# Transformer block on one core: other places, inside a token tile's 24 steps, for the turns of the values, for the norm of the next tile and for the exponential's table

## Chip, core and metric

The kernel is one program on one core of a Trainium2 chip. The metric is the time of the whole program on the device, in microseconds (us). TensorE is called PE below, VectorE DVE, ScalarE ACT, GpSimd POOL; SP is the engine that issues the DMAs.

## What is computed

For 2048 rows `x` (4 batches of 512) of width 1024:

```python
xn = layernorm(x)
q, k, v = (xn @ Wq.T + bq), (xn @ Wk.T + bk), (xn @ Wv.T + bv)   # 32 heads of 32
scores = einsum('bshd,bsgd->bshg', q, k) / sqrt(32)   # heads h against heads g, within one token
scores = where(scores > 0.001, scores, -inf)
attn = softmax(scores)                                # over g
ctx = einsum('bshg,bsgd->bshd', attn, v)
h = silu(xn @ Wg.T) * (xn @ Wu.T)                     # Wg, Wu, Wd: int4 times a scale per group
out = x + (ctx @ Wo.T + bo) + h @ Wd.T
```

The attention is between the 32 heads of one token, so each token has a 32 by 32 matrix of scores and no token looks at another.

## The kernel before

Numbers are kept as pairs of fp16 parts, a high one and a residual, and each product takes three matmuls (high by high, low by high, high by low).

**Stages.** The profile shows four. An opening (until about 79 us of the span) turns the weights and projects tile 0 meanwhile. Then 16 tiles of 128 tokens: `tile_2(i)` for i = 1 to 15 projects tile i and does the attention of tile i-1, and `tile_2(16)` does the attention of the last one beside the output projection. Tiles 2 to 14 are a loop. From about 803 us on the output projection ends and the gate, up and down products of the feed forward part follow; nothing of that is touched.

**One tile.** `tile_2` has 24 steps, s = 0 to 23, on each engine. In a step PE runs 6 matmuls 128x512 of the projections of tile i (`project`, L499); four steps make a unit, 6 units are q, k and v (units 0 and 1 are q, 2 and 3 are k, 4 and 5 are v). After the matmuls of a step PE runs what the table `STEPS` names for it, always a group of 8 matmuls 128x128:

- S0 to S3: `scores` of tile i-1 (L529). ACT copies each from PSUM with 4 instructions (`scores_out`, L784).
- T4 to T7: `batch`, turns of the values of tile i-1 (L513); R0 to R3: turns of the queries of tile i (L513). Both alternate between two PSUM banks: even numbers are copied out by ACT (L774, semaphore `batch_out_act`), odd ones by DVE (L999, `batch_out_dve`), and a turn waits until the turn two before it, T6 before R0 included, has been copied out. T4 also waits for the residual of unit 5 and R0 for that of unit 1 (`unit_lo`, by POOL).
- V0 to V3: `head_products` of tile i-1 (L546), copied out by ACT (L807), their residual by DVE (L1028).
- X: no matmul; the split of the normalised x of tile i+1 into its parts, high by ACT (L756), residual by DVE (L975).

**Beside the table** each engine has further work at steps given by constants. A unit, done at the end of step 3, 7, 11 and so on, is copied by DVE (L992), then its high part by ACT (L768, 2 instructions) and its residual by POOL (L1174). The softmax of tile i-1 is a chain: `softmax_shift` at SHIFT_AT (DVE L1006 and L1010, needs all four S copies), `exponentials` at EXP_AT (ACT L790), `softmax_mask` at MASK_AT (DVE L1014, L1017), `softmax_divide` at DIVIDE_AT (DVE L1021, L1023), then at P_AT the split of the result, high by ACT (`prob_hi`, L798, 8 instructions), residual by POOL (L1174). The norm of tile i+1 is another: `layer_stats` at STATS_AT (DVE L959 to L964), `root` at ROOT_AT (ACT L750), `layer_norm` at NORM_AT (DVE L968, L970), then X.

**Order within a step.** Every engine runs its instructions in program order. On ACT a step's `STEPS` entries come first, then root, exponentials and prob_hi, then the unit's high part; on DVE the unit's copy comes first, then the entries, then stats, norm, shift, mask and divide.

**The tables of ACT.** Sqrt and Exp need different tables, Copy runs with either. The compiler puts an ACT_TABLE_LOAD ahead of an instruction whose table isn't there: in the loop one before the Sqrt (L750) and one before the Exp (L790).

**SP** issues for a tile, in this order: the load of x of tile i+1, four stores of contexts, the turn of x of tile i+1 (`turn_x`, a transposing DMA, waits for X), four turns of the probabilities, the store of the turned x, the turn of the keys (waits for unit 3).

Of the kernel before, what the change touches and what calls it, by code (L numbers as in the profile page):

```python
# [33 lines left out]
ACT = mybir.ActivationFunctionType  # L34
# [7 lines left out]
def build(nc, x_in, Wq, bq, Wk, bk, Wv, bv, Wo, bo, gate_q, gate_s, up_q, up_s, down_q, down_s, out):  # L42
# [9 lines left out]
    TT = T // P  # L52
# [16 lines left out]
    with ExitStack() as whole:  # L69
        def sem(name):  # L70
            return whole.enter_context(nc.semaphore(name))

        def sb(stack, name, shape, dt):
            return stack.enter_context(nc.sbuf_tensor(name, shape, dt))


        ident32 = sb(whole, "ident32", [P, P], F32)
# [5 lines left out]
        with ExitStack() as st:  # L83
# [7 lines left out]
            ln_small = sb(st, "ln_small", [P, 8], F32)  # L91
# [52 lines left out]
        const_ready = sem("const_ready")  # L144
# [69 lines left out]
        def anchor(eng):  # L214


            eng.sem_inc(anchors, 1)
# [7 lines left out]

        STEPS = [["S0"], ["S1"], ["S2"], ["S3"], ["X", "T4"], ["T5"], ["T6"], ["T7"], [], [], [], [], ["R0"], ["R1"],
                 ["R2"], ["R3"], [], ["V0"], ["V1"], ["V2"], ["V3"], [], [], []]
        QUARTERS = len(STEPS)  # L230

        STATS_AT, ROOT_AT, NORM_AT, SHIFT_AT, EXP_AT, MASK_AT, DIVIDE_AT, P_AT = 0, 2, 2, 3, 4, 5, 6, 8

        LAST_UNITS = (QUARTERS - 2) // 2

# [29 lines left out]
        def steps_of(i, s):  # L265

            for name in STEPS[s]:
                kind, n = name[0], int(name[1:] or 0)
# [20 lines left out]
        def projects(i):  # L289
            return not (isinstance(i, int) and i == TT)  # L290
# [446 lines left out]
        def _(act):  # L737
            run = nc.scalar.activation
# [9 lines left out]
            def root(i):  # L748
                act.wait_ge(ln_var, i + 1)
                run(ln_small[:, 3:4], ln_small[:, 2:3], ACT.Sqrt).then_inc(ln_std, 1)  # L750

            def x_part(i):
                act.wait_ge(xn_ready, i + 1)

                wait_pos(act, x_turned, i * 16)
                run(x_parts[:, HI, :], x_tile[:], ACT.Copy).then_inc(x_hi, 1)  # L756

            def unit_part(i, u):

                act.wait_ge(unit_copied, i * 6 + (u + 1))  # L760

                if u // 2 == K:
                    wait_pos(act, k_turned, i * 16)
                elif not isinstance(i, int) or i:
                    act.wait_ge(batch_done, i * 8 + (2 * (u // 2) - 4))
                dst, src = stack_view(u, HI), unit_view(u)
                for n in range(2):
                    last = run(dst[n], src, ACT.Copy)  # L768
                last.then_inc(unit_hi, 1)
# [55 lines left out]
            def tile_2(i):  # L825
                for s in range(QUARTERS):
# [23 lines left out]
                    if s % 4 == 3 and projects(i):  # L850
                        unit_part(i, s // 4)

            root(0)

            def first_quarter(s):
# [395 lines left out]
        def _(sp):  # L1251
# [16 lines left out]
            def load_x(i):  # L1268

                sp.wait_ge(x_lo, i)  # L1270
                sp.dma_start(x_tile[:], x_rows[bass.ds(i * P, P), :]).then_inc(x_loaded, 16)

            def xt_slot(i):
                return xt_tile[:, :, :].rearrange("p a b -> p (a b)")[:, bass.ds((i % 2) * (2 * KT * P), 2 * KT * P)]

            def turn_x(i):
                sp.wait_ge(x_lo, i + 1)
                anchor(sp)
                if not isinstance(i, int) or i > 1:

                    sp.wait_ge(xt_stored, i * 16 - 16)
                    anchor(sp)
                    sp.wait_ge(unit_done, i * 6 - 6)
                    anchor(sp)
                sp.dma_start_transpose(xt_slot(i).rearrange("p (n t) -> p n t", t=P),
                                       x_parts[:, :, :].rearrange("p a b -> p (a b)")).then_inc(x_turned, 16)

            def store_xt(i):
                sp.wait_ge(x_turned, i * 16 + 16)
                anchor(sp)  # L1290
                src = xt_slot(i)
                sp.dma_start(xt_dram.rearrange("t p a k c -> t p (a k c)")[bass.ds(i, 1), :, :]
                             .rearrange("t p c -> (t p) c"), src).then_inc(xt_stored, 16)
# [18 lines left out]
            def store_context(j):  # L1312
                sp.wait_ge(ctx_lo, j * 4 + 4)
                anchor(sp)
                tile = ctx_dram.rearrange("t p r a k g -> t p (r a k g)")[bass.ds(j, 1), :, :]\
                    .rearrange("t (b d) (r c) -> (t d) b r c", d=DH, r=TG)
                for r in range(TG):
                    sp.dma_start(tile[:, :, r, :], ctx_parts[r * DH:(r + 1) * DH, :, :, :, :]
                                 .rearrange("p b a k g -> p b (a k g)")).then_inc(ctx_stored, 16)
# [12 lines left out]
            def turn_probs(j, q):  # L1332

                sp.wait_ge(p_lo, j * 4 + (q + 1))
                if q == 0:
                    anchor(sp)
                    wait_pos(sp, pv_done, j * 4)
                anchor(sp)
                at = slice(8 * q, 8 * q + 8)
                sp.dma_start_transpose(probs_t[:, :].rearrange("p (g c) -> p g c", c=P)[:, at, :],  # L1340
                                       p_stack[:, at, :, :].rearrange("p g n h -> p (g n h)"))\
                    .then_inc(p_turned[q], 16)
# [6 lines left out]
            def load_wo(n):  # L1349
                if n >= 2:  # L1350
                    sp.wait_ge(wo_turned, 2 * (n - 1))
                sp.dma_start(wo_rows[:, n % 2, :], Wo[n * P:(n + 1) * P, :]).then_inc(wo_loaded[n % 2], 16)

            def tile_2(i):
                if not isinstance(i, int) or i + 1 < TT:
                    load_x(i + 1)
                if not isinstance(i, int) or i > 1:
                    store_context(i - 2)
                if not isinstance(i, int) or i + 1 < TT:
                    turn_x(i + 1)  # L1360
                if not projects(i):
                    for n in range(2, KT):
                        load_wo(n)
                for q in range(4):
                    turn_probs(i - 1, q)
                if not isinstance(i, int) or i + 1 < TT:
                    store_xt(i + 1)
                if projects(i):
                    turn_k(i)
                if not projects(i):  # L1370

                    sp.wait_ge(unit_done, 6 * TT)
                    load_context(1)
                if isinstance(i, int) and i == TT - 1:


                    sp.wait_ge(unit_done, 6 * (TT - 1) + 2)
                    load_wo(0)
                    load_wo(1)
                    sp.wait_ge(ctx_stored, 64 * 2 * CT)  # L1380
                    load_context(0)

            def first_tile():
                turn_x(1)
                turn_k(0)
                store_xt(1)

            walk(sp, first_tile, tile_2)
            store_context(TT - 1)

# [111 lines left out]
```

## Time and profile before

| | us |
|---|---|
| median of 3 runs | 2157.17 |
| lowest and highest | 2156.26, 2157.37 |
| the profiled execution: its own time | 2158.44 |
| its span in the trace | 2156.5 |
| opening, tile 0 and the weights | 0 to 79 |
| tiles 1 to 15 (PE's S0 of tile 1 to S0 of tile 16) | 79.86 to 721.93 |
| tile 16 and the rest | 721.93 to the end |

PE is busy for 2034.0 us of the span, DVE for 1581.5, POOL for 1348.5 and ACT for 1253.2. Of the 603 us from 118 to 721 PE is busy for 554.4, ACT for 415.4, DVE for 366.2 and POOL for 288.0. In a timeline a row is a run of equal instructions: start, duration, engine, line, operation, what it writes and reads, shapes and count; in brackets how long the engine was idle before it, and whose end released it. Ends of matmuls are modelled, so rows of PE overlap by some 0.16 us; distances are taken from start to start.

### The profile page before, as it was taken

How to read it: one execution, taken by the hardware profiler on the slowest of the kernel's cores; microseconds unless marked ns; L12 is line 12 of the kernel's file. 1: busy time of each engine (PE TensorE's matmuls, PEld its weight loads, DVE VectorE, ACT ScalarE, POOL GpSimd, SP SyncE). 2: the span in 40 equal slices, each digit the busy share in tenths (PEclk: the TensorE clock that was granted, in tenths of full speed). 3: DMA queues.
4: the chain of work that ended last, by engine and by line, in shares of the span. 5: the costliest groups of instructions: out<-in, count | busy, mean ns of one | idle time of the engine just before them, and what ended most of it. 6: DMA issues, size and time to landing. Idle time of an engine off the chain costs nothing. (4 is left out here: it accounts for less than half of the span.)

```text
span 2156.5 us, 36938 instructions
## 1 busy us (share of the span) xinstructions
PE 2034.0 (94%) x10880; PEld 973.1 (45%) x10880; DVE 1581.5 (73%) x1584; ACT 1253.2 (58%) x2017; POOL 1348.5 (63%) x769
## 2 busy tenths in 40 slices
PE   8899899989999899989999999999999999999996
PEld 5454445544554444424444444444444444444444
DVE  5565656565656420099999999899989998999897
ACT  4577666766676531226566665666566656565653
POOL 1344454445444200018888888888888888888886
PEclk9999999999999999999999999999999999999998
DMA  8354345444533536211122122112211221122118
GB/s 289 86 118 94 88 93 118 90 88 94 120 88 69 147 93 235 59 44 50 49 66 55 49 58 62 51 49 68 59 44 49 68 58 44 49 68 58 44 25 317
DMA packets 330006, 185.97 MB, mean 86 GB/s; under 512 B 269168, under 2 KB 306032, under 8 KB 329968
## 3 DMA queue, kind: packets, MB, share of 16 engines
q1 hardware_dynamic: 329968, 185.46, 33.0%
q8 instruction: 24, 0.39, 0.1%
q14 instruction: 14, 0.11, 0.0%
HBM read 96.29 MB, written 25.17 MB: 56 GB/s over the span
## 5 line engine op out<-in xcount | busy, mean ns | idle before, releaser
L644 PE MATMUL banks<-xt,lower 128*128 128x512 f16 x3584 | 861.7, 379 | 29.9 <-ACT lower L895 16.2
L1212 POOL TENSOR_TENSOR acc<-acc,lower 128x1024 f32<-128x1024 f32 x327 | 772.0, 2366 | 175.2 <-ACT lower L922 175.2
L922 ACT ACTIVATE lower<-banks,down_scale 128x512 f32<-128x512 f32 x654 | 413.8, 683 | 355.2 <-PE banks L669 263.6
L1099 DVE SCALAR_TENSOR_TENSOR lower<-banks,gate_scale,lower 128x1024 f32<-128x1024 f32 x392 | 479.2, 1277 | 146.2 <-PE banks L644 140.3
L644 PEld LDWEIGHTS banks<-xt,lower 128*128 128x128 f16 x3584 | 337.4, 98 | 486.5 <-DVE lower L1099 80.2
L499 PE MATMUL banks<-wt,xt_tile 128*128 128x512 f16 x2304 | 548.5, 383 | 4.2 <-ACT wt L743 2.6
L1099 DVE SCALAR_TENSOR_TENSOR lower<-banks,up_scale,lower 128x1024 f32<-128x1024 f32 x392 | 479.5, 1278 | 51.0 <-PE banks L644 44.9
L1174 POOL TENSOR_TENSOR stacks<-unit,stacks 128x512 f16<-128x512 f32 x192 | 247.0, 1307 | 375.9 <-ACT stacks L768 375.9
L669 PE MATMUL banks<-lower 128*128 (+1 forms) x1792 | 458.6, 380 | 4.6 <-DMA lower<-lower 4.4
L499 PEld LDWEIGHTS banks<-wt,xt_tile 128*128 (+1 forms) x2304 | 216.7, 99 | 220.1 <-issue 9.9
L669 PEld LDWEIGHTS banks<-lower 128*128 (+1 forms) x1792 | 175.4, 98 | 216.9 <-issue 17.1
L1218 POOL TENSOR_TENSOR lower<-lower 128x1024 f32<-128x1024 f32 x54 | 127.5, 2361 | 191.0 <-DVE lower L1099 191.0
L768 ACT ACTIVATE stacks<-unit 128x512 f16<-128x512 f32 x192 | 110.1, 621 | 131.6 <-DVE unit L992 128.8
L586 PE MATMUL banks<-lower 128*128 128x512 f16 x768 | 170.5, 382 | 3.4 <-ACT acc L820 2.6
L1028 DVE TENSOR_TENSOR ctx_parts<-banks,ctx_parts 32x256 f16<-32x256 f32 x256 | 107.4, 420 | 83.8 <-ACT ctx_parts L807 80.7
L1121 DVE SCALAR_TENSOR_TENSOR acc<-banks,down_scale,acc 128x1024 f32<-128x1024 f32 x106 | 135.6, 1279 | 22.3 <-PE banks L669 22.3
L999 DVE COPY turned<-banks 128x1024 f16<-128x1024 f16 x64 | 77.9, 1217 | 64.4 <-PE banks L513 64.4
L513 PE MATMUL banks<-ident,stacks 128*128 128x128 f16 x1024 | 80.3, 223 | 45.4 <-ACT turned L774 27.7
L807 ACT ACTIVATE ctx_parts<-banks 32x256 f16<-32x256 f32 x256 | 96.0, 375 | 45.1 <-PE banks L546 40.9
L1222 POOL TENSOR_TENSOR lower<-lower 128x1024 f32 (+1 forms) x54 | 115.5, 2139 | 2.1 <-ACT lower L909 2.1
L586 PEld LDWEIGHTS banks<-lower 128*128 128x128 f16 x768 | 74.8, 98 | 92.8 <-issue 6.5
L513 PEld LDWEIGHTS banks<-ident,stacks 128*128 128x128 f16 x1024 | 66.3, 100 | 86.9 <-ACT turned L774 34.8
(57 smaller groups left out, 1331.4 us busy)
## 6 DMA issues: line engine op xcount, KB each, us to landing
lower<-in_L_ffn_gate_q_dram SPq DMA_DIRECT2D x28, 512.0 KB, 3.6
lower<-in_L_ffn_up_q_dram SPq DMA_DIRECT2D x28, 512.0 KB, 4.4
lower<-in_L_ffn_down_q_dram SPq DMA_DIRECT2D x28, 512.0 KB, 3.9
x_tile<-in_L_attn_x_dram SPq DMA_DIRECT2D x16, 512.0 KB, 3.6
xt_scratch<-xt_tile SPq DMA_DIRECT2D x16, 512.0 KB, 2.8
ctx_scratch<-ctx_parts SPq DMA_DIRECT2D x64, 128.0 KB, 2.1
lower<-ctx_scratch SPq DMA_DIRECT2D x4, 2048.0 KB, 9.3
xt<-xt_scratch SPq DMA_DIRECT2D x4, 2048.0 KB, 15.6
```

The costliest lines, as they stand in the source:

```text
L499: last = mm(psum[:, u % 2, :], xt_tile[:, :, :].rearrange("p a b -> p (a b)")[:, bass.ds(at, P)], wt[:, u // 2, wp, k, (u % 2) * BANK:(u % ...
L513: last = turn(batch_bank(m)[:, n * P:(n + 1) * P], stacks[:, mat, 8 * (m % 4) + n, :], ident16[:])
L586: last = mm(psum[:, output_bank(n), :], wo_t[:, wp, k, ho * P:(ho + 1) * P], ctx_t[c % 2][:, :, cp, k, :], start=(k == 0 and m == 0), stop ...
L644: last = mm(psum[:, 2 * (slot % 3) + c, :], gu_t[:, mat, g, :], xt[:, (2 * half + c) * CT:(2 * half + c + 1) * CT, part, g, :], start=(par ...
L669: last = mm(psum[:, bank, :], weights[:, bass.ds((t % 2) * (KT * P) + ho * P, P)], h_flat[:, bass.ds(at, BANK)], start=(part == HI), stop= ...
L922: run(down_tmp[:, buffer, c * BANK:(c + 1) * BANK], psum[:, 6 + c, :], ACT.Copy, scale=scale)\
L1099: v.scalar_tensor_tensor(out=acc_of[:, half, :], in0=gu_pair(slot % 3), scalar=scale[:, :, :].rearrange("p t k -> p (t k)")[:, bass.ds(t * ...
L1121: v.scalar_tensor_tensor(out=acc[:, half, ho, :], in0=gu_pair(slot % 3), scalar=down_scale[:, :, :].rearrange("p h t -> p (h t)")[:, bass. ...
L1174: return g.tensor_tensor(dst, src, hi, ALU.subtract)
L1212: g.tensor_tensor(acc[:, half, ho, :], acc[:, half, ho, :], down_tmp[:, buffer, :], ALU.add).then_inc(down_added, 1)
L1218: g.tensor_tensor(h_sb[:, half, :], h_sb[:, half, :], u_acc[:, half, :], ALU.mult).then_inc(h_done, 1)
L1222: g.tensor_tensor(h_part(t, half, LO), h_sb[:, half, :], h_part(t, half, HI), ALU.subtract)\
```

## The change

The table gets other places for T4 to T7, X, V0 and V1. The statistics, the root and the norm of the next x go from steps 0 and 2 to steps 8, 9 and 10, so behind the softmax of the same tile; the exponential goes from step 4 to 5, mask and divide from 5 and 6 to 7 and 7. Behind each Sqrt ACT gets an Exp of one column of the identity matrix with scale 0, whose result is not used; so Exp's table is loaded there. The first Sqrt of the program waits for the identity matrix too. SP turns x behind the turns of the probabilities.

```diff
-        STEPS = [["S0"], ["S1"], ["S2"], ["S3"], ["X", "T4"], ["T5"], ["T6"], ["T7"], [], [], [], [], ["R0"], ["R1"],
-                 ["R2"], ["R3"], [], ["V0"], ["V1"], ["V2"], ["V3"], [], [], []]
+        STEPS = [["S0"], ["S1"], ["S2"], ["S3"], [], ["T4"], ["T5"], [], [], ["T6"], ["T7"], ["X"], ["R0"], ["R1"],
+                 ["R2"], ["R3"], ["V0"], ["V1"], [], ["V2"], ["V3"], [], [], []]
-        STATS_AT, ROOT_AT, NORM_AT, SHIFT_AT, EXP_AT, MASK_AT, DIVIDE_AT, P_AT = 0, 2, 2, 3, 4, 5, 6, 8
+        STATS_AT, ROOT_AT, NORM_AT, SHIFT_AT, EXP_AT, MASK_AT, DIVIDE_AT, P_AT = 8, 9, 10, 3, 5, 7, 7, 8
             def root(i):
                 act.wait_ge(ln_var, i + 1)
                 run(ln_small[:, 3:4], ln_small[:, 2:3], ACT.Sqrt).then_inc(ln_std, 1)
+                run(ln_small[:, 5:6], ident32[:, 0:1], ACT.Exp, scale=0.0)
...
+            act.wait_ge(const_ready, 2)
             root(0)
...
-                if not isinstance(i, int) or i + 1 < TT:
-                    turn_x(i + 1)
...
                 for q in range(4):
                     turn_probs(i - 1, q)
                 if not isinstance(i, int) or i + 1 < TT:
+                    turn_x(i + 1)
                     store_xt(i + 1)
```

ACT in the loop of tiles 2 to 14, before, from T4's copy out (L774) on: Exp with its load, T6's copy out, the high part of unit 1 (L768), then the split of the probabilities (L798).

```order
L774 ACTIVATE turned<-banks 128x128x8 [waits pv_done,batch_done]
L790 ACT_TABLE_LOAD
L790 ACTIVATE p_c<-p_c 128x1024 [waits shifted]
L772 REGISTER_ALU
L774 ACTIVATE turned<-banks 128x128x8 [waits pv_done,batch_done]
L760 REGISTER_ALU
L768 ACTIVATE stacks<-unit 128x16x32 [waits batch_done,unit_copied]
L768 ACTIVATE stacks<-unit 128x16x32
L295 REGISTER_ALU [waits norm_done]
L798 ACTIVATE p_stack<-p_c 128x8x32 [waits p_turned0]
```

The same engine and loop in the changed kernel, from the end of that split on (L799 is the split, L775 a copy out, L757 the high part of x).

```order
L799 ACTIVATE p_stack<-p_c 128x8x32 [waits p_turned3]
L799 ACTIVATE p_stack<-p_c 128x8x32
L773 REGISTER_ALU
L775 ACTIVATE turned<-banks 128x128x8 [waits pv_done,batch_done]
L749 REGISTER_ALU
L750 ACT_TABLE_LOAD
L750 ACTIVATE ln_small<-ln_small 128x1 [waits ln_var]
L751 ACT_TABLE_LOAD
L751 ACTIVATE ln_small<-ident 128x1
L295 ISA [waits xn_ready]
L757 ACTIVATE x_parts<-x_tile 128x1024 [waits x_turned]
```

T6's copy out now stands behind the split of the probabilities; behind it, ahead of the copies of R0 and R2, stand two table loads, the Sqrt, the added Exp, x and unit 2.

PE in the same loop, before: T6 and T7, the projections between, and R0. The names in brackets are the semaphores that a row waits for.

```order
L513 MATMUL banks<-ident,stacks 128x128 [waits batch_out_act]
L513 MATMUL banks<-ident,stacks 128x128 x7
L499 MATMUL banks<-wt,xt_tile 128x512 x6
L513 MATMUL banks<-ident,stacks 128x128 [waits batch_out_dve]
L513 MATMUL banks<-ident,stacks 128x128 x7
L499 MATMUL banks<-wt,xt_tile 128x512 [waits unit_copied]
L499 MATMUL banks<-wt,xt_tile 128x512 x23
L499 MATMUL banks<-wt,xt_tile 128x512 [waits unit_copied]
L499 MATMUL banks<-wt,xt_tile 128x512 x5
L513 MATMUL banks<-ident,stacks 128x128 [waits batch_out_act,unit_lo]
L513 MATMUL banks<-ident,stacks 128x128 x7
L499 MATMUL banks<-wt,xt_tile 128x512 x6
```

And changed, from T6 on.

```order
L513 MATMUL banks<-ident,stacks 128x128 [waits batch_out_act]
L513 MATMUL banks<-ident,stacks 128x128 x7
L499 MATMUL banks<-wt,xt_tile 128x512 x6
L513 MATMUL banks<-ident,stacks 128x128 [waits batch_out_dve]
L513 MATMUL banks<-ident,stacks 128x128 x7
L499 MATMUL banks<-wt,xt_tile 128x512 x6
L499 MATMUL banks<-wt,xt_tile 128x512 [waits unit_copied]
L499 MATMUL banks<-wt,xt_tile 128x512 x5
L513 MATMUL banks<-ident,stacks 128x128 [waits batch_out_act,unit_lo]
L513 MATMUL banks<-ident,stacks 128x128 x7
L499 MATMUL banks<-wt,xt_tile 128x512 x6
L513 MATMUL banks<-ident,stacks 128x128 [waits batch_out_dve]
```

The waits of R0 and R1 for the banks are the same ones, but T6 and T7 now run three steps before R0 and R1 instead of six.

The start of the program on ACT, before:

```order
L736 UNCONDITIONAL_BRANCH [waits barrier_Pool_Activation_PE_DVE_SP_release]
L750 ACT_TABLE_LOAD
L750 ACTIVATE ln_small<-ln_small 128x1 [waits ln_var]
L756 ACTIVATE x_parts<-x_tile 128x1024 [waits xn_ready]
L743 ACTIVATE wt<-banks 128x8x128 [waits w_turned] x9
```

and changed:

```order
L736 UNCONDITIONAL_BRANCH [waits barrier_Pool_Activation_PE_DVE_SP_release]
L750 ACT_TABLE_LOAD [waits ln_var]
L750 ACTIVATE ln_small<-ln_small 128x1 [waits const_ready]
L751 ACT_TABLE_LOAD
L751 ACTIVATE ln_small<-ident 128x1
L757 ACTIVATE x_parts<-x_tile 128x1024 [waits xn_ready]
```

The first table load now stands behind the wait for the variance (`ln_var`), and a second one behind the Sqrt.

## Rows read from the trace of the kernel before

**Rows 1.** Timeline of PE, one tile of the loop; columns as told above.

```profile
422.42 0.61 PE L529 MATMUL banks<-turned 128*128 128x128 f16 x8
...
435.01 0.62 PE L513 MATMUL banks<-ident,stacks 128*128 128x128 f16 x8 [1.97 <-ACT turned L774]
...
437.41 0.62 PE L513 MATMUL banks<-ident,stacks 128*128 128x128 f16 x8 [0.48 <-DVE turned L999]
...
445.75 0.62 PE L513 MATMUL banks<-ident,stacks 128*128 128x128 f16 x8 [1.24 <-POOL stacks L1174]
...
447.50 0.61 PE L513 MATMUL banks<-ident,stacks 128*128 128x128 f16 x8
...
458.09 0.62 PE L546 MATMUL banks<-probs_t,turned 128*128 128x128 f16 x8 [0.43 <-DVE ctx_parts L1028]
...
465.48 0.61 PE L529 MATMUL banks<-turned 128*128 128x128 f16 x8
```

**Rows 2.** Timeline of ACT, same tile.

```profile
428.55 1.28 ACT L750 ACT_TABLE_LOAD   x1
...
430.07 1.54 ACT L784 ACTIVATE s_c<-banks 32x256 f32<-32x256 f32 x4
...
443.17 2.54 ACT L798 ACTIVATE p_stack<-p_c 128x256 f16<-128x256 f32 x8
445.62 1.13 ACT L768 ACTIVATE stacks<-unit 128x512 f16<-128x512 f32 x2
446.66 1.00 ACT L774 ACTIVATE turned<-banks 128x1024 f16<-128x1024 f16 x1
```

**Rows 3.** Timeline of DVE, same tile.

```profile
430.28 0.81 DVE L970 TENSOR_SCALAR x_tile<-x_tile,ln_small 128x1024 f32<-128x1024 f32 x1
...
434.04 2.18 DVE L975 TENSOR_TENSOR x_parts<-x_tile,x_parts 128x1024 f16<-128x1024 f32 x1
...
437.36 1.22 DVE L1014 SCALAR_TENSOR_TENSOR p_c<-s_c,p_c 128x1024 f32<-128x1024 f32 x1
...
440.25 1.22 DVE L1023 TENSOR_TENSOR p_c<-p_c,sums 128x1024 f32<-128x1024 f32 x1
```

**Rows 4.** Timeline of all engines, tile 15, which has no norm and no X.

```profile
688.53 1.22 DVE L1006 TENSOR_REDUCE sums<-s_c 128x32 f32<-128x1024 f32 x1 [1.58 <-ACT s_c L784]
...
689.75 3.25 POOL L1174 TENSOR_TENSOR stacks<-unit,stacks 128x512 f16<-128x512 f32 x2 [5.15 <-ACT stacks L768]
689.78 2.20 DVE L1010 TENSOR_TENSOR p_c<-s_c,sums 128x1024 f32<-128x1024 f32 x1
```

**Rows 5.** Timeline of POOL, the tile of rows 1.

```profile
445.57 5.08 POOL L1174 TENSOR_TENSOR p_stack<-p_c,p_stack 128x256 f16<-128x256 f32 x8
```

**Rows 6.** PE's first scores of tiles 1 and 2.

```profile
79.86 0.61 PE L529 MATMUL banks<-turned 128*128 128x128 f16 x8
...
120.95 0.61 PE L529 MATMUL banks<-turned 128*128 128x128 f16 x8
```

**Rows 7.** Timeline of ACT in the opening.

```profile
0.74 1.28 ACT L750 ACT_TABLE_LOAD   x1 [0.74 <-PEq L1489]
5.91 0.20 ACT L750 ACTIVATE ln_small<-ln_small 128x1 f32<-128x1 f32 x1 [3.88 <-DVE ln_small L964]
7.19 1.06 ACT L756 ACTIVATE x_parts<-x_tile 128x1024 f16<-128x1024 f32 x1 [1.08 <-DVE x_tile L970]
...
55.97 0.20 ACT L750 ACTIVATE ln_small<-ln_small 128x1 f32<-128x1 f32 x1 [3.23 <-DVE ln_small L964]
```

**Rows 8.** PE by stretch: from, to, length, busy (matmuls), granted clock, DMA share, GB/s.

```profile
434.82:440.02 5.20, 4.53 (x32) 1.00 0.45 84
477.89:483.09 5.20, 5.01 (x28) 0.67 0.45 84
```

**Rows 9.** Timeline of PE in the tile of the second stretch.

```profile
478.08 0.62 PE L513 MATMUL banks<-ident,stacks 128*128 128x128 f16 x8 [1.97 <-ACT turned L774]
...
488.82 0.62 PE L513 MATMUL banks<-ident,stacks 128*128 128x128 f16 x8 [0.23 <-POOL stacks L1174]
```

## The prediction

> **What bounds the kernel now.** I read first the busy shares of the page, then PE's timeline of one tile, and then, engine by engine, who holds PE up. PE is busy for 94% of the span, and nothing else comes near, so only idle time of PE counts, and only in the stage that the change touches. There the tiles are alike: PE's S0 comes at 422.42 and again at 465.48 [rows 1], and all 13 tiles of the loop take these 43.07 us. A step with a group takes 1.75 (R0 to R1), so a tile without any wait would take 38.2 us. The 4.85 missing stand in four places of [rows 1]: T6 comes 2.1 late (idle 1.97, for ACT's copy of T4), T7 0.65 late, R0 1.5 late (idle 1.24, for POOL's residual of unit 1), V2 0.6 late.
>
> ACT's rows say why T4 is copied late: a table load of 1.28 and the Sqrt push the fourth S copy to 430.07 [rows 2], and the high part of x stands ahead of T4's copy too. DVE's say why R0 is late: the chain from the mask at 437.36 to the product at 440.25 runs without a gap, and unit 1's copy stands behind it [rows 3]. So the change goes at the right places: it takes the Sqrt, X and a table load out of the stretch ahead of the exponential, and copies unit 1 ahead of the mask. What is asked is what comes last then.
>
> **The tile after the change, walked from S0 = 0.** The sum of PE's own work stays, the same groups of 8 and of 6. PE's places without waits: T6 14.3, T7 16.0, R0 19.1, R1 20.8, R2 22.5.
>
> *Softmax.* The S copies run without the Sqrt between them and end at 7.5 (before: 430.07 + 1.54 - 422.42 = 9.2). Maximum 1.22, to 8.8. The subtraction takes 1.22 when POOL is idle. Here it starts beside POOL's residual of unit 0, as in tile 15, which has neither norm nor X: there the same instruction took 2.20, and POOL's pair 3.25 [rows 4]. So it ends at 11.0. T5's copy 1.2, unit 1's copy 0.7: 12.7. Mask and sum 1.22 each, reciprocal 0.35: 15.6. The last product takes 1.22 alone, but unit 1's residual is now on POOL from about 14.0 to 16.3, since unit 1 is copied early: it ends at 16.8 if nothing holds it, at 17.8 with all the delay of tile 15's row. I take 17.5, the rest of POOL's second instruction.
>
> The Trainium skill (page "SBUF — State Buffer", section "Who interferes with whom") says that a VectorE instruction with two inputs in SBUF contends with a GpSimd instruction that reads SBUF, as an exclusive lock. By that rule the product waits until 16.3 and ends at 17.5; tile 15's subtraction agrees, 2.20 against 1.22. Without the rule the tile would be 0.7 shorter.
>
> *First new wait, R0.* The 8 copies of the split start at 17.5 and take 2.45 (443.17 to 445.62 [rows 2]). T6's copy stands behind them since the split is at step 8 and T6 at step 9; it takes 1.0 and ends at 21.0. R0 has T6's bank, so it comes at 21.1 instead of 19.1: **2.0 of waiting**. T7's copy on DVE (behind the product and the statistics, 1.9) ends by 20.5 and R1 needs it at 22.8, so this hides. Unit 1's residual is there at 16.3: R0's old wait is gone.
>
> *Second new wait, R2.* It needs R0's copy out, since they share a bank. On ACT stand, one behind the other from T6's copy at 21.0: load 1.28, Sqrt 0.20, load 1.28, the added Exp 0.1 to 0.2, the high part of x 1.05, unit 2 1.05, R0's copy 1.0. That is 6.1, and PE has 3.5 of work from R0 to R2: **2.6 of waiting**, whatever the softmax did. The norm itself (0.81 on DVE [rows 3]) runs beside the second load; if it has to wait for one of the eight residuals of the split on POOL (5.08 for 8, so 0.63 each [rows 5]), x comes 0.2 later: 0 to 0.2 more, I take none.
>
> *What goes.* T6 and T7 have the copies that they wait for (T4's, T5's) long before; V0 and V1 one step earlier give ACT and DVE a step to copy out ahead of V2, whose 0.6 goes. X's residual on DVE was 2.18, held up by POOL [rows 3]; it now falls between two POOL jobs. The turn of x is issued some 12 us later and is next read 14 us after that; behind it on SP stand its store and the turn of the keys, which waits for unit 3 anyway, the same place as before. The probabilities' turns come first now and gain. I cost SP at nothing; if the turn of the keys landed late, S0 would wait.
>
> So a tile has 4.6 of waits instead of 4.85: **42.8 us against 43.07**, bounds 42.1 (product free) and 43.1 (product held for all of it, norm held up).
>
> **Tile 1 and the opening.** Tile 1 took 41.09 (79.86 to 120.95 [rows 6]), since Sqrt's table was still loaded from the start; now it pays both loads as the others: +1.7. In the opening the first load ran at 0.74, long before the variance; the Sqrt came at 5.91 and x at 7.19 after 1.08 of waiting for the norm [rows 7]. Now load, Sqrt, load and Exp follow each other behind the variance: 1.3 for the first, 0.3 for the second beyond those 1.08. The turn of x and the weights' loads behind it on SP wait for that: +1.6, and nothing there shows slack. Tile 1's Sqrt at 55.97 [rows 7] gets the Exp's load behind it, ahead of two weight copies for which PE waits: 0 to 1.4, I take 1.0.
>
> Sum without the clock: 1.6 + 1.0 + 1.7 - 13 x 0.27 = +0.8. Tile 15 has no norm: it keeps the 2.0 before R0 and loses as much elsewhere; tile 16 runs at PE's own pace with small waits on both sides: 0 for both, 1.5 either way.
>
> **The clock.** The mean granted clock of a stretch of 5.2 us from T6 on is 1.00 in the tile of [rows 1] and 0.67 in the next [rows 8]; so it is in 5 of the 13 tiles: part of the stretch runs at the lower level, 1.2 instead of 2.4 GHz, always just behind T6's wait of 1.97, and never behind R0's wait of 1.24. A third of 5.2 is 1.7 us of PE work lost. Today it costs nothing: in such a tile R0 comes 488.82 - 478.08 = 10.74 behind T6, as in the other, only its idle time is 0.23 instead of 1.24 [rows 9], because R0 waits for DVE, not for PE. After the change the longest wait is R2's, 2.6, and behind it nothing waits for anything but PE until the next tile: T, R and V all have their operands early. There the 1.7 is paid in full. How often is the open question: 5 of 13 at 1.97; at 2.6 more, I take 8 of 14 and 1.6 each: **+12.8**. R0's wait of 2.0 may be followed by it too, but R2's wait covers that.
>
> Sum: 2158.44 + 0.8 + 12.8 = 2172.0 for an execution like the profiled one, which is 1.3 above the median of the runs shown: 2170.8, I say **2171**. 0.2% (4.3 us) is about what a measurement of this kernel can tell from no change.
>
> **Rivals.**
> - *The clock isn't lowered behind R2's wait, or only where it hides.* Only +0.8 stays: 2158, no change. For it: the waits per tile are as long as before in sum. Against: 5 of 13 at a shorter wait. Chance 0.22.
> - *Faster: the product is not held up and the clock costs nothing.* The point from which it decides is whether POOL's residual of unit 1 is over when DVE reaches the product (15.6 against 16.3 by my walk). A tile is then 42.1 to 42.2 and the sum 2157.2 + 0.8 - 14 x 0.65 = 2149. Chance 0.12.
> - *Every tile pays the clock*: 14 x 1.7 = 24, so 2182. Chance 0.12.
> - *A table switch costs more than its load.* If each of the two switches behind T6's copy held ACT for as long again as its load (another 1.28), R2 would wait 5.2, 36 us in sum: 2207. In the trace the load at 428.55 ends and the Sqrt follows within 0.02; against it. Chance 0.02.
> - *All waits go*, as the places suggest: it needs T6 copied ahead of the split, and the program's order on ACT has it behind. 14 x 4.8 would give 2090. Chance 0.02.
>
> The Trainium skill (page "ScalarE: Activation LUTs", section "What ACT_TABLE_LOAD costs") gives 1283 ns for the load plus 1380 ns of drain for each switch. By it R2 would wait 2.8 longer and the time would be 2210, about the fourth rival's. The trace agrees on the 1.28 and shows no drain around it.
>
> **The numbers.** Forecast 2171, chance 0.50 (between 2163 and 2178). Range 2151 to 2183: it takes in the rivals at 2158 and 2182 and nearly that at 2149, and leaves out 2207 and 2090. Faster by over 0.2%: 0.14 (the second rival and the last). Within 0.2%: 0.22 (the first). Slower: 0.64 (the forecast, the third and the fourth).
>
> **What would show it.** In the timeline of PE after: T6 and T7 with no idle time, R0 with about 1.9 released by ACT's copy out, R2 with about 2.4 to 2.5, V2 with none; S0 to S0 42.8 in tiles without a lowered clock and 44.4 in tiles with it; granted clock below 1 behind R2 in some 8 of 14 tiles. On ACT, T6's copy right behind the split; on DVE, the product at 1.9 instead of 1.22. Wrong would be: R2 not waiting, S0 waiting for the keys' turn, the Exp of the softmax with a load of its own, or the opening's first PE rows unmoved.

## The result, and the profile after

The changed kernel takes 2179.43 us (median of 4 runs, 2178.86 to 2179.65), the kernel before 2157.27 beside it: ratio 1.0101, 95% interval 1.0084 to 1.0119. It is 1% slower, 8.4 us above the forecast of 2171 and inside the range. The profiled execution has a span of 2177.8, 21.3 more than before.

The timeline of PE in one tile of the loop, which answers to [rows 1]; with it the next S0.

```profile
437.35 0.61 PE L529 MATMUL banks<-turned 128*128 128x128 f16 x8
...
451.70 0.61 PE L513 MATMUL banks<-ident,stacks 128*128 128x128 f16 x8
...
453.44 0.61 PE L513 MATMUL banks<-ident,stacks 128*128 128x128 f16 x8
...
458.25 0.62 PE L513 MATMUL banks<-ident,stacks 128*128 128x128 f16 x8 [1.61 <-ACT turned L775]
...
460.45 1.46 PE L499 MATMUL banks<-wt,xt_tile 128*128 128x512 f16 x6
464.31 0.62 PE L513 MATMUL banks<-ident,stacks 128*128 128x128 f16 x8 [2.40 <-ACT turned L775]
464.77 2.02 PE L499 MATMUL banks<-wt,xt_tile 128*128 128x512 f16 x6
466.59 1.06 PE L513 MATMUL banks<-ident,stacks 128*128 128x128 f16 x8
467.44 2.20 PE L499 MATMUL banks<-wt,xt_tile 128*128 128x512 f16 x6
...
474.26 0.61 PE L546 MATMUL banks<-probs_t,turned 128*128 128x128 f16 x8
...
481.62 0.56 PE L529 MATMUL banks<-turned 128*128 128x128 f16 x7
```

T6 (451.70), T7 (453.44) and V2 (474.26) have no idle time in brackets: three of the four old waits are gone. R0 waits 1.61 and R2 2.40, both for a copy out by ACT. Behind R2 the same six matmuls take 2.02 and 2.20 instead of the 1.46 ahead of it, and a group of turns 1.06 instead of 0.61. That is the lowered clock; the time that PE spends at the lower level in one go is called a lowered stretch below. S0 to S0 is 44.27.

The timeline of ACT in the same tile, which answers to [rows 2].

```profile
454.73 2.56 ACT L799 ACTIVATE p_stack<-p_c 128x256 f16<-128x256 f32 x8 [3.54 <-DVE p_c L1025]
457.19 1.00 ACT L775 ACTIVATE turned<-banks 128x1024 f16<-128x1024 f16 x1
458.21 1.28 ACT L750 ACT_TABLE_LOAD   x1
459.51 0.20 ACT L750 ACTIVATE ln_small<-ln_small 128x1 f32<-128x1 f32 x1
459.73 1.28 ACT L751 ACT_TABLE_LOAD   x1
461.02 0.20 ACT L751 ACTIVATE ln_small<-ident 128x1 f32<-128x1 f32 x1
461.25 1.06 ACT L757 ACTIVATE x_parts<-x_tile 128x1024 f16<-128x1024 f32 x1
462.22 1.13 ACT L769 ACTIVATE stacks<-unit 128x512 f16<-128x512 f32 x2
463.26 1.00 ACT L775 ACTIVATE turned<-banks 128x1024 f16<-128x1024 f16 x1
```

T6's copy (457.19) stands right behind the split; PE's R0 follows 0.06 behind its end. From there to the end of R0's copy (464.26) ACT has no gap over 0.05: that row of instructions is what R2 waits for.

DVE in the same tile, which answers to [rows 3].

```profile
446.07 2.20 DVE L1012 TENSOR_TENSOR p_c<-s_c,sums 128x1024 f32<-128x1024 f32 x1
...
452.81 1.80 DVE L1025 TENSOR_TENSOR p_c<-p_c,sums 128x1024 f32<-128x1024 f32 x1
...
459.94 1.20 DVE L972 TENSOR_SCALAR x_tile<-x_tile,ln_small 128x1024 f32<-128x1024 f32 x1
```

And POOL's residual of unit 1 beside the product:

```profile
451.26 2.27 POOL L1176 TENSOR_TENSOR stacks<-unit,stacks 128x512 f16<-128x512 f32 x2 [1.97 <-ACT stacks L769]
```

Subtraction, product and norm take 2.20, 1.80 and 1.20, each beside a job of POOL; alone they took 1.22, 1.22 and 0.81.

Two neighbouring tiles by stretch (columns: from, to, length, busy time of PE, its weight loads, DVE, ACT and POOL, granted clock, DMA share, GB/s), which answers to [rows 8].

```profile
480.80:525.00 44.20, 40.19 (x273) 21.75 (x272) 27.41 (x40) 30.27 (x62) 19.66 (x20) 0.96 0.43 95
525.00:567.60 42.60, 38.58 (x273) 21.07 (x272) 27.38 (x40) 30.27 (x62) 19.66 (x20) 1.00 0.44 96
```

The second, tile 11 (S0 at 525.90, next at 568.51), is the only one of tiles 1 to 14 without a lowered clock. It has the same waits and takes 42.61; the others take 44.10 to 44.28. So a lowered stretch costs 1.66, and it came 13 times.

**Where the 21.3 us come from.** Up to S0 of tile 1: 79.86 to 83.32, +3.5. Tiles 1 to 14: 600.96 to 617.86, +16.9; of this the clock is 13 x 1.66 = +21.6, the tiles without it are 13 x (42.61 - 43.07) = -6.0, and tile 1 without it +1.3 (42.43 in the first experiment, 41.09 before). Tile 15: 41.12 to 40.65, -0.5. From tile 16's S0 to the end: +1.4, in two parts of some 0.7. One falls in tile 16, the other near the end, where 76 matmuls of PE behind a wait of 4.40 for a DMA take 18.84 instead of 18.26. In both places a lowered stretch lasts twice as long as in the trace of before; whether the change brought that or chance is not shown.

The opening on ACT, which answers to [rows 7].

```profile
6.08 1.28 ACT L750 ACT_TABLE_LOAD   x1 [6.08 <-DVE ln_small L966]
...
9.00 1.04 ACT L757 ACTIVATE x_parts<-x_tile 128x1024 f16<-128x1024 f32 x1
...
57.93 0.20 ACT L750 ACTIVATE ln_small<-ln_small 128x1 f32<-128x1 f32 x1 [1.94 <-DVE ln_small L966]
58.15 1.28 ACT L751 ACT_TABLE_LOAD   x1
59.45 0.20 ACT L751 ACTIVATE ln_small<-ident 128x1 f32<-128x1 f32 x1
59.55 1.92 ACT L743 ACTIVATE wt<-banks 128x1024 f16<-128x1024 f32 x2
```

x comes at 9.00 instead of 7.19, and tile 1's Sqrt at 57.93 instead of 55.97: 2.0 late. Behind that Sqrt the load and the Exp put the two weight copies from 56.08 to 59.55, 1.5 later still, and PE waits for exactly these. ACT's copies and PE's row there, before:

```profile
56.08 1.92 ACT L743 ACTIVATE wt<-banks 128x1024 f16<-128x1024 f32 x2
...
58.45 2.10 PE L499 MATMUL banks<-wt,xt_tile 128*128 128x512 f16 x6 [2.56 <-ACT wt L743]
```

and PE's after:

```profile
61.92 1.94 PE L499 MATMUL banks<-wt,xt_tile 128*128 128x512 f16 x6 [4.06 <-ACT wt L743]
```

### The profile page after: what moved, and what is told of

Same layout as the page of the kernel before. It is cut to its first block and busy times, and to the rows that moved or that the text cites. A ratio compares the mean times of both kernels' runs of the same rounds, so it can differ in the third digit from the quotient of the medians.

```text
span 2177.8 us, 36959 instructions
## 1 busy us (share of the span) xinstructions
PE 2043.0 (94%) x10880; PEld 981.0 (45%) x10880; DVE 1598.8 (73%) x1584; ACT 1262.6 (58%) x2037; POOL 1336.5 (61%) x769
## 5 line engine op out<-in xcount | busy, mean ns | idle before, releaser
L499 PE MATMUL banks<-wt,xt_tile 128*128 128x512 f16 x2304 | 558.6, 388 | 5.7 <-ACT wt L743 4.1
L1176 POOL TENSOR_TENSOR stacks<-unit,stacks 128x512 f16<-128x512 f32 x192 | 233.6, 1237 | 376.3 <-ACT stacks L769 376.3
L994 DVE SCALAR_TENSOR_TENSOR unit<-banks,bias_qkv 128x512 f32<-128x512 f32 x96 | 65.8, 686 | 125.9 <-PE banks L499 124.9
L1176 POOL TENSOR_TENSOR p_stack<-p_c,p_stack 128x256 f16<-128x256 f32 x128 | 81.0, 672 | 60.9 <-ACT p_stack L799 60.9
```

The lines of the kernel that those rows point to most:

```text
L499: last = mm(psum[:, u % 2, :], xt_tile[:, :, :].rearrange("p a b -> p (a b)")[:, bass.ds(at, P)], wt[:, u // 2, wp, k, (u % 2) * BANK:(u % ...
L1176: return g.tensor_tensor(dst, src, hi, ALU.subtract)
```

## The experiments

A kernel with the added Exp has the line numbers of the changed kernel in its rows, one without it those of the old kernel; the added matmuls shift the lines behind them by four.

### Is it the clock behind R2's wait?

PE gets 10 matmuls 128x512 ahead of R2 in tiles 1 to 14, once R0 has long been issued. They write a bank that is free then, and their result isn't used; they only fill the wait.

```diff
                         if kind == "R":
+                            if n == 2 and not (isinstance(i, int) and i == TT - 1):
+                                pe.wait_ge(s_out, i * 4)
+                                for _ in range(10):
+                                    mm(psum[:, 4, :], ident16[:], wt[:, 0, HI, 0, 0:BANK], start=True, stop=True)
                             batch(i, n)
```

> The changed kernel with 10 more matmuls of 512 columns in front of R2 in tiles 1 to 14 (their result is not used; they cover about 2.1 us of R2's wait, so that PE isn't idle there). Theory A (the lowered clock behind R2's wait is what makes a tile 44.27 instead of 42.61): R2 comes at the same place, 26.97 behind S0, with about 0.3 idle before it, no lowered clock behind it, every tile 42.6, and 13 x 1.67 = 21.7 us less than the changed kernel: about 2157.7. Theory B (the time is lost to the waits themselves, the clock only goes with them): tiles stay at 44.27 and the time at 2179, or goes up by what the added matmuls don't hide.

Measured: 2159.66 (10 runs, 2158.32 to 2160.76), ratio to before 1.0011 [1.0001, 1.0020]. PE around R2:

```profile
449.29 2.32 PE L606 MATMUL banks<-wt,ident 128*128 128x512 f16 x10
451.86 0.62 PE L513 MATMUL banks<-ident,stacks 128*128 128x128 f16 x8 [0.25 <-ACT turned L779]
```

R2 comes as late as in the changed kernel (26.97 behind S0), only the idle time is filled. No tile has a lowered clock, and all of tiles 2 to 14 take 42.60 to 42.62, less than the 43.07 of the old kernel. R0's wait of 1.62 is the same too (S0 of tile 1 comes 0.85 later), and 20 us are gone: what makes the changed kernel slower than the old one in tiles 2 to 14 is the clock alone. Tile 1 takes 42.43 here, so its 1.3 over the 41.09 of before are not the clock's.

### The added Exp and its load

The changed kernel without the added Exp and without the wait for the identity matrix at the start.

```diff
                 run(ln_small[:, 3:4], ln_small[:, 2:3], ACT.Sqrt).then_inc(ln_std, 1)
-                run(ln_small[:, 5:6], ident32[:, 0:1], ACT.Exp, scale=0.0)
...
-            act.wait_ge(const_ready, 2)
             root(0)
```

> The changed kernel without the added Exp behind the Sqrt (and without the wait for the identity matrix). Theory A (R2 waits for a chain on ACT from T6's copy on; the Exp's own load fits into ACT's 1.0 us of idle time ahead of the exponential): R2 comes 1.5 earlier, at 25.5, its wait is about 0.9 to 1.1 and too short for a lowered clock, a tile takes 41.1, the opening loses its 3.4: 2179.4 - 42.5 - 3.4 = 2133. Theory B (the load falls back on the softmax chain and moves the mask by 1.28): R0 1.3 later, R2 only 0.2 earlier, tiles 42.4, 2152.

Measured: 2175.67 (4 runs, 2174.18 to 2179.24), ratio 1.0083 [1.0066, 1.0100]. S0 of tile 1 is at 80.09, so the opening gets its 3.2 back. The tiles don't, and neither theory holds: R2 comes at 26.99, with the same wait of 2.41, in all of tiles 1 to 14 a lowered stretch begins there, and tiles 2 to 14 take 44.29 to 44.32. ACT behind the split, and DVE beside it, say why:

```profile
456.50 0.20 ACT L750 ACTIVATE ln_small<-ln_small 128x1 f32<-128x1 f32 x1
458.26 1.06 ACT L756 ACTIVATE x_parts<-x_tile 128x1024 f16<-128x1024 f32 x1 [1.56 <-DVE x_tile L970]
```

```profile
456.73 0.16 DVE L968 RECIPROCAL ln_small<-ln_small 128x1 f32<-128x1 f32 x1 [2.14 <-ACT ln_small L750]
456.93 1.21 DVE L970 TENSOR_SCALAR x_tile<-x_tile,ln_small 128x1024 f32<-128x1024 f32 x1
```

From the Sqrt's start to x are 1.76 without the Exp and 461.25 - 459.51 = 1.74 with it. The reciprocal and the norm, which POOL holds to 1.21, take just as long as the load and the Exp. The added load was hidden in the loop, and only in the opening did it lie on the path.

The other way round: the kernel before with this Exp and this wait alone.

```diff
                 run(ln_small[:, 3:4], ln_small[:, 2:3], ACT.Sqrt).then_inc(ln_std, 1)
+                run(ln_small[:, 5:6], ident32[:, 0:1], ACT.Exp, scale=0.0)
...
+            act.wait_ge(const_ready, 2)
             root(0)
```

> One part alone: the kernel before, places as they were, with the added Exp behind each Sqrt and the wait for the identity matrix. Theory A (the Sqrt stands between the S copies there, so a second load moves the fourth S copy and with it the softmax chain that sets R0): R0 comes 1.5 later in every tile, a tile takes 44.5 or a little more where the clock is lowered behind R0's longer wait; with 3.4 in the opening and 2.8 in tile 1 about 2183. Theory B (as in the changed kernel without the Exp, where its load turned out to be covered): only the opening's 3.4, 2160.

Measured: 2199.87 (4 runs, 2198.66 to 2201.03), ratio 1.0194 [1.0177, 1.0211]. Where the norm stands among the S copies, the load is in the way of everything: T6 waits 3.27 instead of 1.97. Ten of tiles 2 to 14 take 45.51 to 45.53 instead of 43.07. The last four S copies end 1.5 later, and the subtraction now meets POOL (DVE):

```profile
460.17 2.20 DVE L1012 TENSOR_TENSOR p_c<-s_c,sums 128x1024 f32<-128x1024 f32 x1
```

1.5 and 2.20 - 1.22 = 1.0 give the 2.4. The second term was missing in what I expected. A lowered clock shows in 11 of 14 tiles, but tiles 7, 10 and 13, which have none, take 45.51 too: mostly it stays behind the softmax's chain, as in the old kernel. In tiles 2 to 5 the stretch lasts 6.8 us, and there it comes through in three: 45.71, 46.30 and 46.46 for tiles 2, 3 and 5, 45.53 for tile 4.

### The waits of R0 and R2

In the changed kernel T6 goes from step 9 to step 8, so that its copy stands ahead of the split.

```diff
-        STEPS = [["S0"], ["S1"], ["S2"], ["S3"], [], ["T4"], ["T5"], [], [], ["T6"], ["T7"], ["X"], ["R0"], ["R1"],
+        STEPS = [["S0"], ["S1"], ["S2"], ["S3"], [], ["T4"], ["T5"], [], ["T6"], [], ["T7"], ["X"], ["R0"], ["R1"],
```

> The changed kernel with T6 one step earlier (step 8), so that ACT copies it out ahead of the split of the probabilities. Theory A (R2 is set by one chain on ACT from the end of the softmax on, R0's wait is only the first part of it): R0's wait goes, R2 comes 1.0 earlier (25.95, T6's copy has left the chain) and waits 3.4, the clock is still lowered behind it; tile 41.6 + 1.7 = 43.3, 2165. Theory B (two waits that each stand for themselves): R0's 1.8 goes and R2's wait stays 2.4; tile 42.4, 2153.

Measured: median 2168.33, but spread from 2150.99 to 2181.86 over 10 runs, ratio 1.0045 [1.0007, 1.0083]. R0 waits no more, R2 3.16. The tiles come in three lengths in one trace: 41.47 to 41.58 (tiles 1, 3, 4 and 6), 43.25 (tiles 2, 5 and 7) and 44.37 to 44.43 (tiles 8 to 14). PE behind R2 in one of the last kind, and the granted clock of such a stretch beside the same stretch of a tile of 41.57:

```profile
493.92 1.03 PE L513 MATMUL banks<-ident,stacks 128*128 128x128 f16 x8 [3.16 <-ACT turned L775]
494.75 2.77 PE L499 MATMUL banks<-wt,xt_tile 128*128 128x512 f16 x6
```

```profile
491.50:500.50 9.00, 6.58 (x33) 0.62 0.77 177
320.00:329.00 9.00, 8.73 (x71) 1.00 0.69 161
```

0.62 over 9.0 us is 2 x 0.38 x 9.0 = 6.8 us at the lower level. By the same sum the changed kernel's 0.96 over 44.2 is 3.5. So the clock stays down twice as long here. It falls 1 us ahead of R2, while PE still waits: the granted clock is 1.00 from 492.6 to 492.8 and 0.50 from 493.0 on. The ten runs differ in their mean granted clock as in their time: 0.988 to 0.989 in the three from 2151.0 to 2154.4, 0.972 to 0.974 in the four from 2178.6 to 2181.9.

To see whether the spread is the clock's, the same kernel with R2's wait filled by 14 matmuls.

```diff
                         if kind == "R":
+                            if n == 2 and not (isinstance(i, int) and i == TT - 1):
+                                pe.wait_ge(s_out, i * 4)
+                                for _ in range(14):
+                                    mm(psum[:, 4, :], ident16[:], wt[:, 0, HI, 0, 0:BANK], start=True, stop=True)
                             batch(i, n)
```

> T6 at step 8 as in e4, with 14 more matmuls of 512 columns in front of R2 in tiles 1 to 14 (their result is not used; about 3 us of the 3.17 of idle time). e4's ten runs lie between 2151 and 2182 at mean granted clocks of 0.989 down to 0.972. Theory A (that spread and 1.7 to 2.8 us of a tile are the lowered clock's, in R2's wait and behind it): every tile 41.6, all runs within 6 us of each other, about 2144. Theory B (something else varies between the runs): the spread stays.

Measured: 2145.96 (4 runs, 2143.87 to 2146.64), ratio 0.9941 [0.9925, 0.9958]. Tiles 2 to 14 take 41.55 to 41.57, none has a lowered clock, and the spread is 3 us instead of 31. It is the clock's. With it out of the way, moving T6 by one step is worth 42.61 - 41.56 = 1.05 a tile, as R2 comes 25.94 behind S0 instead of 26.97.

### The places alone

The kernel before, with V0 and V1 one step earlier and nothing else.

```diff
-                 ["R2"], ["R3"], [], ["V0"], ["V1"], ["V2"], ["V3"], [], [], []]
+                 ["R2"], ["R3"], ["V0"], ["V1"], [], ["V2"], ["V3"], [], [], []]
```

> One part alone: the kernel before with V0 and V1 one step earlier (steps 16 and 17). Theory A (V2's wait for V0's residual is the only thing that this touches, and nothing comes late in its place): V2's 0.6 goes in 14 tiles and 0.5 in tile 15, a tile takes 42.5, about 2148.5. Theory B (V0's operands or the end of the tile come late instead): 2157.

Measured: 2146.47 (4 runs, 2145.20 to 2146.71), ratio 0.9943 [0.9927, 0.9960]. Tiles take 42.20 to 42.22 instead of 43.07. Of the waits left, T7's 0.48 and R0's 1.24 are as before; T6's:

```profile
428.35 0.62 PE L513 MATMUL banks<-ident,stacks 128*128 128x128 f16 x8 [1.72 <-ACT turned L774]
```

V2's is gone, and T6's is 1.72 instead of 1.97, since V3's copies are earlier too. At 1.72 no tile has a lowered clock. This piece of the change is a gain by itself.

Now all the places of T and V in the kernel before, with the norm and X left at the start of the tile.

```diff
-        STEPS = [["S0"], ["S1"], ["S2"], ["S3"], ["X", "T4"], ["T5"], ["T6"], ["T7"], [], [], [], [], ["R0"], ["R1"],
-                 ["R2"], ["R3"], [], ["V0"], ["V1"], ["V2"], ["V3"], [], [], []]
+        STEPS = [["S0"], ["S1"], ["S2"], ["S3"], ["X"], ["T4"], ["T5"], [], [], ["T6"], ["T7"], [], ["R0"], ["R1"],
+                 ["R2"], ["R3"], ["V0"], ["V1"], [], ["V2"], ["V3"], [], [], []]
```

> One part alone: the kernel before with the changed places of T4 to T7, V0 and V1; norm, X and softmax stay where they were, no added Exp. Theory A (the turns and the unit chain are two waits, and spreading the turns moves the waiting of T6 and T7 to R0, which the softmax on DVE sets): no wait at T6 and T7, R0 at 23.1 as in e6 but after 4.0 of waiting in one piece, no wait at V2; 42.2 for a tile and 1.7 to 2.8 more for the clock lowered behind R0, which nothing hides: about 2146 + 14 x 2.2 = 2177. Theory B (a long wait in one piece costs no more than the same in parts): 42.2, 2146.

Measured: 2191.48 (4 runs, 2185.74 to 2196.55), ratio 1.0164 [1.0147, 1.0181]. Slower as expected, but by more. A tile without a lowered clock takes 43.90, the 8 of 14 with one 44.1 to 46.7. PE, and ACT behind it:

```profile
276.75 0.62 PE L513 MATMUL banks<-ident,stacks 128*128 128x128 f16 x8 [1.45 <-DVE turned L999]
...
283.41 1.02 PE L513 MATMUL banks<-ident,stacks 128*128 128x128 f16 x8 [3.07 <-ACT turned L774]
```

```profile
278.85 1.15 ACT L768 ACTIVATE stacks<-unit 128x512 f16<-128x512 f32 x2 [5.52 <-DVE unit L992]
279.90 2.54 ACT L798 ACTIVATE p_stack<-p_c 128x256 f16<-128x256 f32 x8
282.35 1.00 ACT L774 ACTIVATE turned<-banks 128x1024 f16<-128x1024 f16 x1
```

I had taken R0's release to be the residual of unit 1, as before. It is ACT's copy of T6 (282.35), behind unit 1's high part and the split. So R0's new wait comes with the places alone, T6's behind the split, and doesn't need the later norm. T7 waits for DVE's copy of T5, which stands behind a mask of 2.00 that POOL holds up.

### Taking the chain away from R2

In the changed kernel: no added Exp; T6 at step 8; the norm so late that the Sqrt's load stands behind R0's copy and x behind R2's; SP turns the keys ahead of x's store.

```diff
-        STEPS = [["S0"], ["S1"], ["S2"], ["S3"], [], ["T4"], ["T5"], [], [], ["T6"], ["T7"], ["X"], ["R0"], ["R1"],
-                 ["R2"], ["R3"], ["V0"], ["V1"], [], ["V2"], ["V3"], [], [], []]
+        STEPS = [["S0"], ["S1"], ["S2"], ["S3"], [], ["T4"], ["T5"], [], ["T6"], [], ["T7"], [], ["R0"], ["R1"],
+                 ["R2"], ["R3", "X"], ["V0"], ["V1"], [], ["V2"], ["V3"], [], [], []]
-        STATS_AT, ROOT_AT, NORM_AT, SHIFT_AT, EXP_AT, MASK_AT, DIVIDE_AT, P_AT = 8, 9, 10, 3, 5, 7, 7, 8
+        STATS_AT, ROOT_AT, NORM_AT, SHIFT_AT, EXP_AT, MASK_AT, DIVIDE_AT, P_AT = 10, 12, 13, 3, 5, 7, 7, 8
...
                     turn_x(i + 1)
-                    store_xt(i + 1)
                 if projects(i):
                     turn_k(i)
+                if not isinstance(i, int) or i + 1 < TT:
+                    store_xt(i + 1)
```

> The changed kernel without the added Exp, T6 at step 8, statistics at step 10, Sqrt at 12, norm at 13 and X at 15 (behind the copies of R0 and R2), and the turn of the keys ahead of the store of x on SP. Theory A (both waits are what ACT does between the softmax and R0's copy): neither R0 nor R2 waits more than 0.3, no lowered clock, a tile takes 38.3 to 39.3: about 2101. Theory B (something else then comes last, the turn of the keys above all, which now lands at about 36.5 against an S0 at 38.2): S0 waits 1 to 2, tiles about 40, 2118.

Measured: 2105.10 (4 runs, 2104.24 to 2106.00), ratio 0.9759 [0.9742, 0.9775]. Tiles take 39.10, with one wait left, R2's of 0.54; no lowered clock. On ACT R0's copy stands behind the high part of unit 2, and that waited 1.03 for DVE's copy of unit 2, ahead of which DVE had the statistics of the next x (449.61 to 451.43, the unit's copy at 451.45). So one number more is changed.

```diff
-        STATS_AT, ROOT_AT, NORM_AT, SHIFT_AT, EXP_AT, MASK_AT, DIVIDE_AT, P_AT = 10, 12, 13, 3, 5, 7, 7, 8
+        STATS_AT, ROOT_AT, NORM_AT, SHIFT_AT, EXP_AT, MASK_AT, DIVIDE_AT, P_AT = 11, 12, 13, 3, 5, 7, 7, 8
```

> e7 with the statistics at step 11 instead of 10, so behind the copy of unit 2 on DVE. In e7 R2 still waits 0.54 for R0's copy, which stands on ACT behind unit 2, whose copy DVE makes behind the statistics. Theory A (that is the whole of it): R2 doesn't wait, a tile takes 38.6, 2105 - 14 x 0.5 = 2098. Theory B (the turn of the keys, which landed 0.24 ahead of S0 in e7, comes last): S0 waits instead, 2103 to 2105.

Measured: 2093.10 (4 runs, 2091.24 to 2094.31), ratio 0.9697 [0.9681, 0.9714], the best of all. ACT and then PE of one tile:

```profile
444.65 1.00 ACT L774 ACTIVATE turned<-banks 128x1024 f16<-128x1024 f16 x1
445.67 1.28 ACT L750 ACT_TABLE_LOAD   x1
...
447.07 1.01 ACT L774 ACTIVATE turned<-banks 128x1024 f16<-128x1024 f16 x1
448.80 1.06 ACT L756 ACTIVATE x_parts<-x_tile 128x1024 f16<-128x1024 f32 x1 [0.72 <-DVE x_tile L970]
```

```profile
446.35 0.61 PE L513 MATMUL banks<-ident,stacks 128*128 128x128 f16 x8
...
461.98 0.61 PE L529 MATMUL banks<-turned 128*128 128x128 f16 x8
```

R0's copy (444.65) is out before the table is loaded, and R2 (446.35) finds its bank free. No group of the tile waits, all of tiles 1 to 14 take 38.23 or 38.24, PE's own pace, and the clock is at its upper level in all of them. Of 65.6 us gained in the span, tiles 1 to 14 give 600.96 - 535.3 = 65.7. The keys' turn now lands at 423.00 for an S0 at 423.75, so the slack of SP is down to 0.75 from 3.7 in the changed kernel (477.94 for 481.62).

The last one puts T6 back to step 9 in this kernel: R0's wait by itself.

```diff
-        STEPS = [["S0"], ["S1"], ["S2"], ["S3"], [], ["T4"], ["T5"], [], ["T6"], [], ["T7"], [], ["R0"], ["R1"],
+        STEPS = [["S0"], ["S1"], ["S2"], ["S3"], [], ["T4"], ["T5"], [], [], ["T6"], ["T7"], [], ["R0"], ["R1"],
```

> e9 with T6 at step 9 again, as in the changed kernel, so behind the split on ACT. Theory A (R0's wait is T6's copy behind the split and nothing else, R2's was the norm, Sqrt and X ahead of R0's copy): R0 comes at 20.9 after 1.6 of idle time, R2 doesn't wait, a tile takes 40.1, no lowered clock (the idle time is below the 1.97 of before): 2093 + 14 x 1.85 = 2119. Theory B (the waits move on to R2 or to the end of the tile): the same time as e9 or over 2125.

Measured: 2118.16 (4 runs, 2116.51 to 2119.73), ratio 0.9819 [0.9803, 0.9835].

```profile
459.80 0.62 PE L513 MATMUL banks<-ident,stacks 128*128 128x128 f16 x8 [1.62 <-ACT turned L774]
```

It is the only wait of a tile, released by T6's copy behind the split, 20.91 behind S0 as in the changed kernel. Tiles take 40.03, 1.79 more than without it, and none has a lowered clock. So of the changed kernel's two waits R0's costs its own length, and R2's its own and the clock's.

## Why the prediction was right where it was, and where not

- **What goes.** T6, T7 and V2 wait no more, as said. For V2 the run with V0 and V1 alone shows it by itself.
- **The softmax.** The S copies end 7.4 behind S0 (7.5 said), the subtraction takes 2.20 (2.20), the product 1.80 and ends 17.3 (17.5). The rule cited of the Trainium skill (page "SBUF — State Buffer", section "Who interferes with whom") fits this product; without it 1.22 had stood there.
- **R0's wait.** R0 comes 20.90 behind S0 (21.1), released by ACT's copy of T6: right in place, cause and, with 1.8, nearly in size. The last experiment shows the cause by taking away all else.
- **R2's wait.** 26.97 - 20.90 = 6.07 from R0 to R2 (6.1), idle 2.40 (2.4 to 2.5). The size is right, but one step of the working was loose: I counted the added load and Exp as terms of the chain, with the norm beside them at no cost. Both ways are equally long (1.74 and 1.76), so taking the load out gains nothing in a tile. "I take none" for the held norm was right only for that reason: it took 1.20 instead of 0.81, covered by the load.
- **The tile without the clock.** 42.61 for 42.8 said: 13 times 0.2, 2.8 us too high with tile 1.
- **The clock.** The mechanism was right: it falls around the end of R2's wait, and nothing covers it there. The term was mis-sized, and this is the miss of the forecast: "8 of 14 and 1.6 each", 12.8, where 13 tiles of 1.66 gave 21.6. The rival "every tile pays the clock", 2182, was the nearer; I gave it 0.12. I had 5 of 13 at a shorter wait and went a little up from there, but a kernel whose tiles are all alike can meet the condition nearly always. A range from 5 to 14 tiles was all that the rows bore out.
- **The opening.** 3.5 for the 2.6 said. The first part was 2.0 for 1.6, the second 1.5 for 1.0: its full price, since the two weight copies were what PE waited for already, 2.56 in the old trace's row at 58.45. That row bore no slack, and I should have taken the upper end.
- **Tiles 15 and 16.** Zero for both; they gave -0.5 and +1.4, within the 1.5 that I left. That the second stays so near is in part luck: the prediction had no term for lowered stretches behind tile 15.
- **The loads.** No switch costs more than its load: Sqrt at 459.51 behind a load of 458.21 + 1.28, and again 461.02 behind 459.73. The drain that the Trainium skill gives (page "ScalarE: Activation LUTs", section "What ACT_TABLE_LOAD costs") does not show here, nor in any run: in each of the twelve traces the median gap is 0.02 us ahead of a load and 0.01 behind it. The fourth rival falls.
- **"All waits go"** was 2090 by my sum and out of reach for the change as it is. With T6 ahead of the split and the norm behind R0's copy it is 2093.

In sum: +0.9 from the opening, -2.8 from the tiles, +8.8 from the clock, +0.9 from the end, 7.8 us of span, and the forecast was 8.4 below the median: I had also taken off 1.3 for an execution above its median, and the profiled one of the changed kernel is only 0.2 above. The tiles' -2.8 hides a part of the clock's miss.

## What to carry to other kernels

Moving work off one wait puts it in front of another: list what stands on the busy engine between the operand's arrival and the copy that the next user of that bank needs, and place long indivisible pieces (a table load, the split of a large tile) behind such a copy, not ahead of it. A wait of PE can cost more than its length (here from 1.97 us on), and as long as another engine's chain comes last behind it, this doesn't show; so look at the granted clock behind each wait, and ask whether something later still covers it. Price such an effect for none and for all of the tiles, and not near the share seen before: kernels whose tiles are alike had it in 5, 7, 10, 12 and 13 of 13 here.

## What was new on the hardware

- **Idle time ahead and the lowered clock.** Longest idle time of PE in a tile, and how many of tiles 2 to 14 have a lowered stretch, in the one traced execution of each kernel:

| kernel | idle, us | tiles with a lowered stretch |
|---|---|---|
| norm late | 0.54 | 0 of 13 |
| norm late, T6 at step 9 | 1.62 | 0 of 13 |
| before, V0 and V1 early | 1.72 | 0 of 13 |
| before | 1.97 | 5 of 13 |
| changed | 2.40 | 12 of 13 |
| changed without the Exp | 2.41 | 13 of 13 |
| places alone | 3.07 | 7 of 13 |
| changed, T6 at step 8 | 3.16 | 10 of 13 |
| Exp alone | 3.27 | 10 of 13 |

In these tiles it never came up to 1.72, and from 1.97 on it did. Above that a longer wait does not bring it more often: what decides whether a given tile is hit stays open, and I ran nothing that tells it apart. Nor is it the longest single wait alone: at the start of tile 16 the old kernel has a lowered stretch behind waits of 1.53 and 1.46 (at 721.47 and 724.00), the changed one behind 1.29 and 1.45 (741.37 and 743.90).

- **It may begin within the wait.** In the changed kernel the stretch begins 26.7 to 28.3 behind S0, so between 0.3 us ahead of R2 and 1.3 behind it, and costs 1.66. With T6 at step 8 it began in tiles 8 to 14 some 1 us ahead of R2, lasted 6.8 us and cost 2.8.
- **One program, many times.** The kernel with T6 at step 8 took 2151 to 2182 us from run to run, following the mean granted clock, and 2144 to 2147 with the wait filled. A few runs of a kernel with such a wait tell little of another that differs by 1%.
- **Filling a wait of PE with matmuls whose result isn't used gives the clock back:** 20 us of 2179 here.
